# Cross-attention over sixteen sequences on one core: the work ahead of the loop re-ordered, with first weight tiles in empty buffers

### What is the reference?

```python
# x, ctx: (16, 512, 512) float32; mask: (16, 512, 512) int32; NH = 16 heads of 32
Q = split_heads(x @ Wq.T + bq)
K = split_heads(ctx @ Wk.T + bk)
V = split_heads(ctx @ Wv.T + bv)
scores = einsum('bhqd,bhkd->bhqk', Q, K) / sqrt(32)
scores = where(mask == 0, -1e9, scores)
c = einsum('bhqk,bhkd->bhqd', softmax(scores), V)      # heads merged to 512 columns
y = c @ Wo.T + bo + x
out = (y - mean(y)) / sqrt(var(y) + 1e-5) * ln_g + ln_b
```

### Which lines change?

It touches what lies ahead of the loop and the first few units in it.

- The first eight Q and K tiles have their weights made in `ctx_hi`/`ctx_lo` (Q) and `wo_hi`/`wo_lo` (K), one quarter each; the scratch copies are then written from these same buffers, Q's at unit -2 and K's at unit 0. The separate splits of the whole Wq and Wk are gone.
- Wk and Wq are loaded in two parts: the first 128 columns ahead of the inputs, the others behind them. Wv and three of the four mask pieces are loaded later, and the first mask lands in `total`.
- The low halves of the first c and x are subtracted on DVE instead of POOL. The split of Wv goes from DVE to ACT and POOL, and the fill of two rows of `k_stack` with -1 from DVE to POOL. DVE fills a small part of `q_stack` with ones for filler matmuls, which come first and without waiting for an input; there are fewer of them later.
- High halves of the first eight tiles alternate between `qk_hi` and the last buffer of `v`. The stack loads are issued in another order.
- bv comes with the other column biases, and `bv_all` lies in `g_all`; bo is loaded with Wo; ln_g and ln_b follow at unit 9.

```diff
@@ -37,7 +37,8 @@
 MADE = 2 * NG
-AWAKE = {-12: 9, -10: 4, -9: 4, -8: 4, -7: 4, -6: 4}
+DUMMIES = 9
+AWAKE = {-10: 2, -6: 6}
 KEPT = 4
@@ -175,6 +176,12 @@
+def hi_place(i):
+    return (i % 2, i // 2) if i < MADE else (0, i - MADE // 2)
 def xattn_program(nc, x, xT, cT, mask, WqT, WkT, WvT, WoT, bq, bk, bv, bo, ln_g, ln_b, out):
...
@@ -216,6 +222,7 @@
         g_all, b_all = sb("g_all", [P, H]), sb("b_all", [P, H])
+        bv_all = g_all[:, :].rearrange("p (g c) -> p g c", g=NG)
         recipT = sb("recipT", [P, NK, P])
@@ -238,12 +245,16 @@
             sem("wv_loaded"), sem("wk_loaded"), sem("wq_loaded"), sem("wo_loaded"))
-        qk_bias_loaded, consts_loaded = sem("qk_bias_loaded"), sem("consts_loaded")
+        wk_first, wq_first = sem("wk_first"), sem("wq_first")
+        col_bias_loaded, bo_loaded = sem("col_bias_loaded"), sem("bo_loaded")
+        consts_loaded, filled = sem("consts_loaded"), sem("filled")
+        first_split = sem("first_split")
         consts_made = sem("consts_made")
...
         first_hi, first_lo = sem("first_hi"), sem("first_lo")
-        wk_split, wq_split, wv_split = sem("wk_split"), sem("wq_split"), sem("wv_split")
+        wv_split = sem("wv_split")
         banks_written, table_loaded = sem("banks_written"), sem("table_loaded")
+        awake = sem("awake")
         bv_wide = sem("bv_wide")
...
@@ -285,28 +296,35 @@
-        def landing(use, t):
+        def landing(use, t, seq=1):
             if use < 2:
                 return (c_raw, x_raw)[use][:, t]
+            if seq == 0:
+                return total[:, t].bitcast(INT32)
             return mask_raw[t % 2][:, 2 + t // 2].bitcast(INT32)
...
         def by_tile(t):
-            return t.rearrange("p n (t c) -> p t n c", t=NK).bitcast(FP32R)
+            return t.rearrange("p n (t c) -> p t n c", t=NK)
+        first_weights = {"Q": (by_tile(ctx_hi[:, :, :]), by_tile(ctx_lo[:, :, :])),
+                         "K": (by_tile(wo_hi[:, :, :]), by_tile(wo_lo[:, :, :]))}
         def make_weights(eng, ops, tile):
+            kind, _, n = tile
             i = PLAN.qk[tile]
-            src = (wq_raw if tile[0] == "Q" else wk_raw)[:, :, tile[2]]
-            if i >= WS:
-                eng.wait_ge(proj_done, PLAN.no[PLAN.qk_list[i - WS]] + 1)
+            src = (wq_raw if kind == "Q" else wk_raw)[:, :, n]
+            hi, lo = (part[:, :, n] for part in first_weights[kind])
             if i:
                 eng.wait_ge(first_lo, i)
-            ops.tensor_copy(w_tile[:, i % WS, 0], src).then_inc(first_hi, 1)
+            ops.tensor_copy(hi, src).then_inc(first_hi, 1)
             eng.wait_ge(first_hi, i + 1)
-            ops.tensor_tensor(w_tile[:, i % WS, 1], src, w_tile[:, i % WS, 0].bitcast(FP32),
-                              ALU.subtract).then_inc(first_lo, 1)
+            ops.tensor_tensor(lo, src, hi.bitcast(FP32), ALU.subtract).then_inc(first_lo, 1)
+        def hi_half(i):
+            return (qk_hi[:, :], v[:, VS - 1].bitcast(FP32R))[hi_place(i)[0]]
@@ -320,8 +338,9 @@
         def _(sp):
-            def load_weight(w, dst, done):
-                sp.dma_start(dst, w.rearrange("(t p) n -> p t n", p=P)).then_inc(done, FULL)
+            def load_weight(w, dst, done, cols=slice(0, H)):
+                sp.dma_start(dst[:, :, cols], w.rearrange("(t p) n -> p t n", p=P)[:, :, cols]
+                             ).then_inc(done, FULL)
@@ -331,14 +350,14 @@
                 elif seq:
-                    sp.wait_ge(wk_scratch, 2 * FULL)
+                    sp.wait_ge(wq_scratch, 2 * FULL)
                 for t in tiles:
-                    sp.dma_start(landing(use, t),
+                    sp.dma_start(landing(use, t, seq),
                                  (cT, xT, mask)[use][seq, t * P:(t + 1) * P, :]).then_inc(
...
-            def scratch(w, parts, split, done):
-                sp.wait_ge(split, 2)
+            def scratch(w, parts, done):
+                sp.wait_ge(first_lo, MADE)
                 for part in range(2):
@@ -347,7 +366,8 @@
                     return
-                sp.wait_ge(proj_done, PLAN.no[PLAN.qk_list[i - WS]] + 1)
+                if i >= MADE + WS:
+                    sp.wait_ge(proj_done, PLAN.no[PLAN.qk_list[i - WS]] + 1)
                 sp.wait_ge(wk_scratch if tile[0] == "K" else wq_scratch, 2 * FULL)
...
@@ -371,14 +389,16 @@
-            load_weight(WkT, probs[:, 0], wk_loaded)
+            first, others = slice(0, P), slice(P, H)
+            load_weight(WkT, probs[:, 0], wk_first, first)
             load_input(0, 0)
-            load_weight(WqT, probs[:, 1], wq_loaded)
+            load_weight(WqT, probs[:, 1], wq_first, first)
             load_input(0, 1)
-            for dst, src in ((bk_s, bk), (bq_s, bq)):
-                sp.dma_start(dst[:, :], src).then_inc(qk_bias_loaded, FULL)
-            load_weight(WvT, probs[:, 2], wv_loaded)
-            load_input(0, 2)
+            for dst, src in ((bk_s, bk), (bq_s, bq), (bv_s, bv)):
+                sp.dma_start(dst[:, :], src).then_inc(col_bias_loaded, FULL)
+            load_weight(WqT, probs[:, 1], wq_loaded, others)
+            load_weight(WkT, probs[:, 0], wk_loaded, others)
+            load_input(0, 2, (0,))
@@ -387,7 +407,8 @@
                 sp.wait_ge(hi_out, i + 1)
-                sp.dma_start(kept[0], qk_hi[:, :].bitcast(FP32)).then_inc(hi_kept, FULL)
+                sp.dma_start(kept[0], hi_half(i).bitcast(FP32)).then_inc(
+                    hi_kept[hi_place(i)[0]], FULL)
                 sp.wait_ge(lo_out, i + 1)
...
@@ -424,34 +445,45 @@
             for y in range(START, END):
-                if PLAN.stack_group(y) and y >= 0:
+                if PLAN.stack_group(y) and y >= 4:
                     stack("Q", PLAN.stack_group(y))
...
                 tile = PLAN.tile(y + 1)
-                if tile and tile[0] in "QK":
+                if tile and tile[0] in "QK" and y != 4:
                     load_weights(tile, 0)
...
                     keep_halves(tile)
-                    if PLAN.qk[tile] < 2:
-                        stack(tile[0], 0)
+                    if tile == ("Q", 0, 0):
+                        stack("K", 0)
+                        stack("Q", 0)
+                        load_input(0, 2, (1, 2, 3))
+                        load_weight(WvT, probs[:, 2], wv_loaded)
+                    if tile == ("K", 0, 1):
+                        stack("Q", 1)
+                        stack("K", 1)
+                if y == -4:
+                    stack("K", 2)
+                    stack("Q", 2)
                 tile = PLAN.tile(y + 1)
-                if tile and tile[0] in "QK":
+                if tile and tile[0] in "QK" and y != 4:
                     load_weights(tile, 1)
-                if PLAN.stack_group(y) and y < 0:
-                    stack("Q", PLAN.stack_group(y))
                 if PLAN.max_group(y) is not None:
...
                     load_input(seq, 2, (0, 1))
-                if PLAN.stack_group(y + 1):
+                if y == 3:
+                    load_weights(PLAN.tile(5), 0)
+                    load_weights(PLAN.tile(5), 1)
+                if PLAN.stack_group(y + 1) and y >= 3:
                     stack("K", PLAN.stack_group(y + 1))
-                if y == -1:
-                    scratch(1, (total[:, :, :], rows[:, :, :]), wq_split, wq_scratch)
-                if y == 2:
-                    scratch(0, (ctx_hi[:, :].bitcast(FP32), ctx_lo[:, :].bitcast(FP32)), wk_split,
+                if y == -2:
+                    scratch(1, (ctx_hi[:, :, :].bitcast(FP32), ctx_lo[:, :, :].bitcast(FP32)),
+                            wq_scratch)
+                if y == 0:
+                    scratch(0, (wo_hi[:, :, :].bitcast(FP32), wo_lo[:, :, :].bitcast(FP32)),
                             wk_scratch)
@@ -462,8 +494,12 @@
                 if y == 3:
+                    sp.wait_ge(wk_scratch, 2 * FULL)
                     load_weight(WoT, wo_raw[:, :, :], wo_loaded)
-                    for dst, src in ((bv_s, bv), (bo_all, bo), (g_all, ln_g), (b_all, ln_b)):
+                    sp.dma_start(bo_all[:, :], bo).then_inc(bo_loaded, FULL)
+                if y == 9:
+                    sp.wait_ge(bv_wo, 1)
+                    for dst, src in ((g_all, ln_g), (b_all, ln_b)):
                         sp.dma_start(dst[:, :], src).then_inc(consts_loaded, FULL)
@@ -479,7 +515,7 @@
         def _(pool):
-            ident = total[:, 0, 0:P]
+            ident = v[:, 0, 0:P]
             nc.gpsimd.memset(ident, 0.0).then_inc(consts_made, 1)
@@ -513,7 +549,7 @@
                     else:
-                        pool.wait_ge(wq_scratch, 2 * FULL)
+                        pool.wait_ge(bias_ready, NC)
                     first = probs[:, (u - 1) % PS]
...
@@ -605,10 +642,12 @@
                     inverse_deviation(NC * (y // UPS) - 1, slice(3, 4))
-                if y == -3:
-                    low_weights(wq_raw, by_tile(total[:, :, :]), by_tile(rows[:, :, :]), wq_split)
```

(119 more changed lines are left out.)

### Where does the old version spend its time?

How to read it: one execution, slowest core, us unless ns; L and a number is a source line. 1 busy time by engine, 2 the same in 40 slices (tenths; PEclk the granted TensorE clock), 3 DMA queues, 4 the chain that set the end, 5 groups by cost and what they waited for, 6 DMA issues and landing times.

```text
span 1657.0 us, 25827 instructions
## 1 busy us (share of the span) xinstructions
PE 1599.7 (97%) x7997; PEld 1027.0 (62%) x7997; DVE 1182.2 (71%) x2863; ACT 1343.7 (81%) x1551; POOL 1395.6 (84%) x870
## 2 busy tenths in 40 slices
PE   7889999999999999999999999999999999999976
PEld 5546666666666666666666666666666666666633
DVE  6547777767767677776767777776776767677775
ACT  3568888887988889888887988889798888888773
POOL 5566889898898989899898888989899898989854
PEclk9989999999999999999999999999999999999989
DMA  7887576775866767686775867677587676768411
GB/s 254 234 229 227 149 237 198 210 222 156 241 188 209 220 173 238 160 247 184 211 222 172 240 166 235 198 210 222 159 242 193 216 207 185 234 161 245 122 29 64
DMA packets 197481, 327.60 MB, mean 198 GB/s; under 512 B 39264, under 2 KB 39264, under 8 KB 197344
## 3 DMA queue, kind: packets, MB, share of 16 engines
q1 hardware_dynamic: 197344, 325.94, 68.2%
HBM read 236.72 MB, written 89.13 MB: 197 GB/s over the span
## 4 chain that ended last, share of the span: by engine, by line
PE 84%; DMA 6%; DVE 3%; ACT 3%; issue 2%; POOL 2%; SPq 0%; DVEq 0%; ACTq 0%; POOLq 0%
PE proj_bank L1205 40%; PE ctx_bank L1109 13%; PE ring L1077 13%; PE exp_banks L1093 13%; DMA stack_scratch<-qk_hi 4%; PE ring L1130 2%; PE ring L1139 1%; ACT probs L677 1%; DVE ring L825 1%; ACT qk_hi L698 1%; DMA b_all<-ln_b_dram 1%; DVE qk_lo L869 1%; POOL total L521 1%; PE ctx_bank L1205 0%; POOL c_lo L499 0%
## 5 line engine op out<-in xcount | busy, mean ns | idle before, releaser
L825 DVE CUSTOM_DVE_ANT_0 ring<-ring,bias 128x512 f32<-128x512 f32 x1024 | 690.4, 711 | 312.9 <-PE ring L1077 312.0
L677 ACT ACTIVATE probs<-exp_banks 128x1024 f32<-128x1024 f32 x512 | 524.3, 1024 | 217.5 <-PE exp_banks L1093 213.1
L648 ACT CAST exp_banks<-biasT 128x1024 f32<-128x1024 bf16 x507 | 515.6, 1017 | 23.5 <-ACT probs L677 0.4
L1077 PE MATMUL ring<-k_stack,q_stack 96*128 96x512 f32 x1024 | 332.9, 402 | 14.1 <-DVE maxes L825 6.0
L1093 PE MATMUL exp_banks<-q_stack,k_stack 98*128 98x512 f32 x1024 | 327.7, 402 | 6.9 <-DVE exp_banks L916 5.9
L529 POOL TENSOR_TENSOR total<-total,probs 128x1024 f32<-128x1024 f32 x124 | 294.8, 2401 | 9.7 <-ACT probs L677 0.9
L521 POOL TENSOR_TENSOR total<-total,probs 128x2048 f32<-128x2048 f32 x62 | 285.9, 4612 | 13.9 <-ACT probs L677 5.3
L521 POOL TENSOR_TENSOR total<-probs 128x2048 f32<-128x2048 f32 x62 | 285.4, 4603 | 0.0
L1109 PE MATMUL ctx_bank<-probs,v 128*32 128x512 f32 x2048 | 276.2, 612 | 4.1 <-DVE recipT L897 4.1
L1077 PEld LDWEIGHTS ring<-k_stack,q_stack 96*128 96x128 f32 x1024 | 194.9, 191 | 74.8 <-DVE maxes L825 21.3
L1093 PEld LDWEIGHTS exp_banks<-q_stack,k_stack 98*128 98x128 f32 x1024 | 193.7, 190 | 60.2 <-DVE exp_banks L916 7.5
(11 more groups left out here) (137 smaller groups left out, 2262.0 us busy)
## 6 DMA issues: line engine op xcount, KB each, us to landing
w_tile<-w_scratch SPq DMA_DIRECT2D x240, 256.0 KB, 3.3
k_stack<-stack_scratch SPq DMA_DIRECT2D x192, 256.0 KB, 4.7
q_stack<-stack_scratch SPq DMA_DIRECT2D x192, 256.0 KB, 6.7
stack_scratch<-qk_hi SPq DMA_DIRECT2D x128, 256.0 KB, 2.6
stack_scratch<-qk_lo SPq DMA_DIRECT2D x128, 256.0 KB, 2.9
c_raw<-cT_dram SPq DMA_DIRECT2D x64, 256.0 KB, 4.0
x_raw<-xT_dram SPq DMA_DIRECT2D x64, 256.0 KB, 4.7
mask_raw<-mask_dram SPq DMA_DIRECT2D x64, 256.0 KB, 5.4
```

The lines of the kernel that those rows point to most:

```text
L648: nc.scalar.copy(exp_banks[:, 2 - 2 * wave:4 - 2 * wave, :], biasT[:, kc:kc + 1, :].to_broadcast([P, 2, L])).then_inc(seeded, 1)
L677: nc.scalar.activation(probs[:, u % PS, 2 - 2 * wave:4 - 2 * wave, :], exp_banks[:, 2 - 2 * wave:4 - 2 * wave, :], ACT.Exp).then_inc(exps, 1)
L825: nc.vector.tensor_tensor_reduce(out=ring[:, n % 2], in0=ring[:, n % 2], in1=bias[:, c], scale=1.0, scalar=LOWEST, op0=ALU.subtract, op1=A ...
L1077: nc.tensor.matmul(ring[:, n % 2], q_stack[0:3 * D, at, c * P:(c + 1) * P], k_stack[0:3 * D, at, :], start=True, stop=True).then_inc(ring_ ...
```

### How fast was the old version?

| what | value |
|---|---|
| median of 3 runs | 1657.27 us (1654.45 to 1658.64) |
| profiled execution: its time, its span | 1658.74 us, 1657.0 us |
| PE busy over the span | 1599.7 us (97%) |
| DVE, ACT, POOL busy | 1182.2 (71%), 1343.7 (81%), 1395.6 us (84%) |
| PE busy in the first 120 us | 91.96 us |
| chain that ended last, by engine | PE 84%, DMA 6%, DVE 3%, ACT 3% |

### Faster or slower?

The edit hardly moved the run time (-0.27%).

| | before | after |
|---|---|---|
| median, 15 runs each | 1656.37 us (1652.02 to 1659.07) | 1651.66 us (1648.54 to 1655.43) |
| ratio after to before | | 0.9973, 95% interval 0.9965 to 0.9982 |
| span of the profiled execution | 1657.0 us | 1649.9 us |
| PE busy over the span | 1599.7 us (97%) | 1600.0 us (97%) |
| chain that ended last | PE 84%, DMA 6% | PE 88%, DMA 4% |

The change gains 4.7 us (0.27%), a fifth of the 24 us that were forecast. TensorE is busy as long over the whole span; only its gaps differ. Its twelve ten-microsecond windows up to 120 us hold 92.2 us of busy time before the change (that is their sum, and not 91.96) and 97.0 after it, 4.8 us more.

What follows compares the result with a forecast made beforehand. TensorE was taken to bound the kernel after some 130 us, so gains lie in the first 120. 7 + 5 - 3 + 10 + 5 = 24 us off 1657.3 gave 1633 us, range 1621 to 1645.

Steps and rivals of the forecast that it cites:

- The place: Start of the kernel: whatever the change gains is gained in the first 120 us and stays gained.
- the constants: VectorE's bv_all, freed by the early load of bv_s from waiting for all constants: 10 us of 12.81 gained.
- the clock: TensorE before 120 us: with fewer gaps the granted clock comes back sooner than in the window at 0.67, another 5 us.
- the early splits: First tiles: subtractions moved to VectorE, its k_stack fill dropped, a quarter of the weights loaded ahead of inputs: 7 us gained.
- the second buffer: ScalarE's 13.2 us wait for the one buffer of high halves: two buffers gain 5 us, TensorE being the next limit.
- GpSimd's new work: Just before the first maxima GpSimd does the low half of Wv and the fill: about 3 us lost.
- a slower case: Moved traffic waits longer, fewer fillers keep the clock low: 17 us and 12 us lost against 24, 1662 us; slower 0.02.

### Why the direction was right and the size wrong

The forecast was 1633 us, 24 us less than before. Measured were 4.7 us less (ratio 0.9973, 0.9965 to 0.9982). The place was right (the gain lies in the first 120 us: TensorE is busy 4.8 us more in them, and at clock 1.00 with hardly a gap after that), but the terms for the constants and for the clock did not come true, and a wait that the change itself creates was left out.

By the timelines the forecast had 9 us won up to the first exponential (7 for the early splits, 5 for the second buffer, less 3 for GpSimd's new work), and the changed kernel is 4.3 us behind there: 13.3 us short. From there to the output bias (bo_all) it had 15 won (10 for the constants, 5 for the clock), and 9.2 were: 5.8 short.

**The main cause: a wait that the sum put at nothing.** The change puts the load of x for the second sequence behind the 2 MB scratch copy of Wq. ScalarE casts that x ahead of its first exponential and of the next V tile's eviction, so it waits 8.80 us for the transfer, and TensorE idles 8.16 us behind it (busy 2.26 us of the window from 60 to 70 us). Here a lead becomes a lag: the first scores start 4.7 us sooner than before, the first exponential 4.3 us later. With x loaded ahead of the scratch copy, and nothing else altered, ScalarE's wait was 1.26 us, TensorE's 0.46, and the kernel took 1647.19 us, ratio 0.9929 (0.9909 to 0.9948) to the kernel before. So this one order costs 7.3 us (about 4 to 11 by the two intervals), more than the whole change gains. The forecast named the scratch writes before the first unit as a danger, but only for a slower case with a small chance, and gave them no term in the sum. All these transfers are issued by one engine, and a 256 KB piece of x took a median of 7.4 us from issue to landing behind the 2 MB and 3.7 us ahead of them. The Trainium skill, "DMA: Bandwidth & Descriptors", section "Queues, rings and completion order", says that the descriptors of an issuing engine's queue are consumed in ring order on each DMA engine. The two medians agree with that.

The order of x is not the whole of the lost lead. The changed kernel issues the 16 KB store of the first maxima 2.6 us sooner than the kernel before, but the store takes 6.6 us instead of 2.6, and SP holds the scratch copy and x behind it: they start with a lag of 1.4 us. With x first the store took 6.7 us as well. What x ahead of that store would bring was not tried.

**Freeing bv_all (V's bias, spread wide) of the constants: 10 us forecast, about 1 us measured when done alone.** This step failed outright. The chain showed 12.81 us in the last constant's load, and I took most of them for the price of that dependence. With only this part of the change on the kernel before, the kernel took 1657.23 us, ratio 0.9993 (0.9981 to 1.0005). TensorE then waited 7.99 us for the weight tile of K 0, which took 13.46 us in the same queue. A chain names the wait that ended last for the work it follows; here another one ended 3.3 us after the time at which VectorE had been released (105.28 us in this run, against 101.97 in the kernel before). The kernel before had that transfer in its trace as well: its two pieces, issued from 92.48 us on, took 12.4 and 13.0 us. The forecast had taken off 2.81 us for the scratch writes and Wo queued close by, and left out the weight tile behind them.

**The whole change still makes up 9.2 us after the first exponential**, 63.43 to 117.73 us before and 67.73 to 112.86 after, both up to the output bias. The stretch took 54.3 us in the kernel before and 53.8 with the freed copy alone, but 42.1 to 45.2 in the changed kernel and all its five variants. So something beside the freed copy is needed. I take it to be K's scratch copy (split Wk, written to DRAM): it is written at 63 us, while TensorE waits for x anyway, and not at 80 us ahead of the weight tile. The 0.5 MB of ln_g and ln_b also stood ahead of that tile and are now loaded later. With the tile's load put back behind Wo, the changed kernel kept its time (ratio 0.9978, 0.9966 to 0.9990), so the tile's own earlier place is not what is needed. Neither the early scratch copy nor the later ln_g and ln_b was tried alone on the kernel before, so this part is an inference, and the two are not told apart.

**The early splits: 7 us forecast, 4.6 seen at the first tiles.** With a quarter of the weights loaded first and the subtractions on VectorE (2.49 us for x_lo instead of 5.80), the high half of Q 0 comes out at 17.38 us instead of 21.93. The mechanism was right and the size too large: from 8.39 us on TensorE's own work fills the chain up to there, so it is the next limit. Of this lead only 1.8 us is left at the last row maximum of the first group. No run changed the splits alone, so what they are worth in the end is not shown.

**Two buffers of high halves (ScalarE's rounded Q and K tiles, which wait to be stored): 5 us forecast, 6.1 measured (about 4 to 8), but probably for another reason.** With a single buffer and all else as changed the kernel took 1660.32 us, ratio 1.001 (1.000 to 1.002). ScalarE waited 22.6 us for it, against 13.2 before and 6.9 with two. I had counted a gain on the old waits. The traces suggest that much of what the second buffer buys is the repair of the new transfer order: with one buffer the longest wait was 11.1 us, for a store issued behind masks and Wv, where the longest before was 4.4. One buffer with the old order of transfers was not tried. Without the second buffer the rest of the change brings nothing. Putting Wv behind the stores shortened ScalarE's wait to 4.1 us with two buffers, and no gain shows (0.9972, 0.9959 to 0.9986); 11.39 us of the chain then went into Wv itself.

**GpSimd's fill and split of Wv: 3 us lost forecast, none measured for the fill.** The changed kernel's chain has 4.62 us of the split and 5.23 of the fill in it, yet moving the fill to GpSimd's idle start gave 0.9976 (0.9964 to 0.9989), no gain. GpSimd was ready for the maxima at 48.3 us, 0.8 us after VectorE had the last of them. The split was not moved alone.

**The clock: 5 us forecast, none seen.** What the granted clock lacks to 1.00, times TensorE's busy time and summed over the ten-microsecond windows of the first 120 us, is 6.2 us in the kernel before and 7.1 in the changed one, an estimate of what the low clock takes in each. The last window at a low clock does end sooner (100 us instead of 110), but there are new ones ahead of it. The low stretches moved from 70 to 110 us to 20 to 40, 60 to 80 and 90 to 100, with idle time of TensorE in or ahead of most of them. After the 8.16 us of idle a matmul of the V tile took 0.63 us instead of 0.39. No run changed the filler matmuls, so whether their smaller number plays a part stays open.

Of the 19 us by which the forecast missed, 7.3 are the load of x. By the timelines some 6 of the other 12 lie in the early lead that came out smaller and was lost on the way to the first exponential, and some 6 in the stretch behind it, where the constants and the clock were to bring 15 us and 9.2 came. No run splits these further. How fast the start would be with the best order of all transfers stays open.

### What carries over to other kernels?

When transfers share one issuing engine, write down what each waiting engine needs next, and check that nothing wide and unhurried (a scratch copy, constants) stands in front of it; then look at what that engine does next in program order, since a cast that waits for a load also holds the exponential and the eviction behind it. A long wait in the chain may be worth only the distance to the next wait that would end there: look for the transfer that lands shortly after. A second buffer that is worth 6 us may be paying for a reordering made in the same change, so measure the parts one at a time.

### What did the runs show of the hardware?

- The DMA engines moved 401 GB/s from 10 to 20 us in the kernel before (loads and nothing else for most of it), and 404 GB/s from 60 to 70 us with x loaded first (loads and scratch writes together). The 16 KB store of the first maxima, issued just behind six stack loads and two stores of 256 KB, took 6.6 us to land in the changed kernel, and 2.6 us in the kernel before, where three such loads and two such stores had been issued in the 5.2 us ahead of it. With one buffer of high halves, where the last store of a half was issued 4.4 us ahead, it took 2.6 us too.
- The fill of 2 partitions by 6144 elements took 5.18 us on VectorE and 5.22 us on GpSimd, while a subtraction of 128x512 elements took 0.69 us on VectorE and 1.3 on GpSimd. I had not expected so narrow an instruction to cost so much, nor the same on both; it has 6144 elements in each of its partitions against the subtraction's 512.
- Profiled spans spread more than the medians: the part from the addition of the output bias on took 1539.3 us in the profile before, 1537.0 in the changed kernel and 1536.2 with x first. That is why the spans differ by 7.1 us where the medians differ by 4.7.
